# Value products in three passes over two batches, with output weights split ahead

**Trace summary.** The page is one execution under the profiler, slowest core; times in us unless marked ns, Lnnn a source line. Parts: engine busy times, 40 slices in busy tenths (PEclk is TensorE's granted clock), DMA queues, the critical chain, the costliest instruction groups (busy, mean ns, idle before and its releaser), DMA issues.

```text
span 1587.4 us, 18487 instructions
## 1 busy us (share of the span) xinstructions
PE 1564.2 (99%) x7312; PEld 1241.0 (78%) x7312; DVE 850.6 (54%) x1282; ACT 488.1 (31%) x725; POOL 220.4 (14%) x255
## 2 busy tenths in 40 slices
PE   7999999999999999999999999999999999999999
PEld 7965666666588888888888888888888888888887
DVE  5545455545498777987779886753222212222121
ACT  5533223223344423453334442223222101112110
POOL 1333222223212310113002120003000000000000
PEclk9999999999999999999999999999999999999999
DMA  9676766667542553225433353074311493111132
GB/s 359 230 245 229 248 195 222 205 204 232 201 185 92 193 206 113 96 91 190 175 113 113 123 209 130 32 205 171 138 48 47 143 281 120 40 49 46 45 128 86
DMA packets 106084, 245.12 MB, mean 154 GB/s; under 512 B 10000, under 2 KB 44944, under 8 KB 104464
## 3 DMA queue, kind: packets, MB, share of 16 engines
q1 hardware_dynamic: 78704, 157.96, 30.9%
q0 software_dynamic: 22400, 77.61, 12.9%
q10 hardware_dynamic: 4896, 8.39, 1.4%
HBM read 157.91 MB, written 86.02 MB: 154 GB/s over the span
## 4 chain that ended last, share of the span: by engine, by line
PE 95%; DMA 3%; DVE 1%; issue 0%; ACT 0%; SPq 0%; POOL 0%; ACTq 0%; POOLq 0%
PE ps_s L773 11%; PE ps_s L775 11%; PE ps_s L774 11%; PE ps_o L773 10%; PE ps_o L775 10%; PE ps_o L774 10%; PE ps_t L774 3%; PE ps_t L773 3%; PE ps_t L775 3%; PE ps_w L825 3%; PE ps_o L813 3%; PE ps_w L813 2%; PE ps_w L773 2%; PE ps_o L825 2%; PE ps_w L775 2%; PE ps_w L774 2%
## 5 line engine op out<-in xcount | busy, mean ns | idle before, releaser
L773 PE MATMUL ps_o<-v_hi,pt_hi 128*128 128x512 f32 x512 | 205.5, 401 | 1.2 <-DVE v_stage L1298 1.2
L773 PE MATMUL ps_s<-m_hi,x_hi 128*128 128x512 f32 x512 | 200.6, 392 | 0.4 <-DVE m_lo L1273 0.4
L775 PE MATMUL ps_o<-v_hi,pt_lo 128*128 128x512 f32 x512 | 200.1, 391 | 0.0
L775 PE MATMUL ps_s<-m_hi,x_lo 128*128 128x512 f32 x512 | 199.5, 390 | 0.0
L774 PE MATMUL ps_o<-v_lo,pt_hi 128*128 128x512 f32 x512 | 199.5, 390 | 0.0
L774 PE MATMUL ps_s<-m_lo,x_hi 128*128 128x512 f32 x512 | 199.3, 389 | 0.0
L1379 DVE TENSOR_TENSOR w_lo<-w_raw,w_hi 128x1024 fp32r<-128x1024 f32 x32 | 39.2, 1224 | 150.5 <-ACT w_hi L1082 150.5
L773 PEld LDWEIGHTS ps_s<-m_hi,x_hi 128*128 128x128 f32 x512 | 96.1, 188 | 29.9 <-issue 9.7
L775 PEld LDWEIGHTS ps_o<-v_hi,pt_lo 128*128 128x128 f32 x512 | 96.1, 188 | 21.1
L775 PEld LDWEIGHTS ps_s<-m_hi,x_lo 128*128 128x128 f32 x512 | 96.1, 188 | 20.1
L773 PEld LDWEIGHTS ps_o<-v_hi,pt_hi 128*128 128x128 f32 x512 | 96.2, 188 | 20.0 <-issue 2.0
(11 more groups left out here) (159 smaller groups left out, 2839.7 us busy)
## 6 DMA issues: line engine op xcount, KB each, us to landing
v_scratch<-v_stage POOLq DMA_DIRECT2D x96, 256.0 KB, 5.7
m_raw<-m_scratch SPq DMA_DIRECT2D x12, 2048.0 KB, 7.9
v_raw<-v_scratch SPq DMA_DIRECT2D x12, 2048.0 KB, 10.4
w_raw<-w SPq DMA_DIRECT2D x44, 512.0 KB, 3.7
m_scratch<-m_stage POOLq DMA_DIRECT2D x48, 384.0 KB, 5.6
wo_ring<-wo SPq DMA_DIRECT2D x32, 512.0 KB, 5.6
wq_ring<-wq_t SPq DMA_DIRECT2D x24, 512.0 KB, 4.6
wkv_raw<-wkv SPq DMA_DIRECT2D x16, 512.0 KB, 7.4
```

The lines of the kernel that those rows point to most:

```text
L773: pe.matmul(ps, w_hi_ap, m_hi_ap, start=first, stop=False)
L775: return pe.matmul(ps, w_lo_ap, m_hi_ap, start=False, stop=final)
```

**Timings so far.**

| what | value |
|---|---|
| time, median of 3 | 1588.84 us |
| profiled execution, own time / span | 1589.62 / 1587.4 us |
| TensorE matmul busy | 1564.2 us (99%) |
| VectorE / ScalarE / GpSimd busy | 850.6 / 488.1 / 220.4 us |
| granted TensorE clock | 1.0 of full speed |
| chain that ended last | TensorE 95%, DMA 3%, VectorE 1% |
| TensorE waits, first wait for the context | 9.9 us |
| TensorE matmul waits, output weights (wo_ring) | 2.3 us |
| TensorE matmul waits, query weights (wq_ring) | 2.4 us |
| TensorE matmul waits in value turns put down to "issue" | 1.5 us |
| woven parts run | 97 to 432 us of the span |

**Reference program.**

```python
q = (query @ Wq + bq).reshape(B, L, NKV, G, HDIM)
k_, v_ = jnp.split(kv @ Wkv + bkv, 2, axis=-1)
scores = jnp.einsum('blkgd,bmkd->bkglm', q, k) * scale
attn = jax.nn.softmax(scores, axis=-1)
o = jnp.einsum('bkglm,bmkd->blkgd', attn, v).reshape(B, L, NHEAD * HDIM)
return o @ Wo + bo
...
x = x + jnp.tanh(g_xattn[0]) * xattn(_layernorm(x), ctx_4096, ...)
x = x + jnp.tanh(g_ffn[0]) * ffn(_layernorm(x), ...)   # silu(x1) * x2, then w3
```

**Modification.** Value turns: before, a turn is one batch and two heads, each head's values (64 columns) in its own half of the PSUM rows, in float32. After, a turn is one head (`u`) and a pair of batches, 128 columns, in three fp32r passes; there are 128 turns either way. For that the values are split on arrival, and the output weights, loaded one head at a time into a ring of four, are split ahead of each part. In pair 0 one half of the rows is batch 0's and the other batch 1's. Key turns keep their float32 matmuls; all woven key turns are now copied out by VectorE, value turns by ScalarE (in parts without key turns VectorE takes pair 1). Key and value turns alternate within a part; 8 value turns move ahead of step 0. Query weights come in halves into a ring of three; key products are stored turn by turn from a ring of four. The probabilities keep two buffers instead of three. Batch 1 to 3 loads of M and V and the score bias follow the new layout in DRAM.

```diff
-W_RING = 2
-V_SLOTS = 5
-M_SLOTS = 3
+WQ_RING = 3
+WO_RING = 4
+V_SLOTS = 4
+M_SLOTS = 4
 M0_SLOTS = 5
 W12_RING = 3
 RES = 3
 
 
 
-WEAVE = ((0, 8, 0, 8), (0, 8, 0, 8), (10, 4, 10, 4), (12, 4, 0, 4),
+WEAVE = ((2, 6, 2, 6), (2, 6, 2, 6), (8, 4, 8, 4), (8, 4, 0, 4),
          (5, 4, 5, 4), (5, 4, 5, 4), (4, 4, 4, 4), (4, 4, 0, 4),
          (6, 4, 6, 4), (6, 4, 6, 4), (8, 8, 0, 8), (0, 8, 0, 8))
+FIRST_VALUES = 8
...
-    return [("V", sg, k, half, b) for k in range(KC) for half in range(2) for b in range(BATCH)]
+    return [("V", sg, k, half, u, pair) for k in range(KC) for half in range(2) for u in range(2)
+            for pair in range(PAIRS)]
...
+def mixed(some, others):
+
+    out, i = [], 0
+    for n, turn in enumerate(some):
+        while i * len(some) < n * len(others):
+            out.append(others[i])
+            i += 1
+        out += with_bias([turn])
+    return out + others[i:]
...
-            parts[n, part] = with_bias(keys[:m]) + values[:v]
+            parts[n, part] = mixed(keys[:m], values[:v])
...
+FIRST = with_bias(key_turns(0)[:16]) + mixed(key_turns(0)[16:], value_turns(0)[:FIRST_VALUES])
...
 def by_act(turn):
 
-    if turn in WOVEN_AT:
-        return WOVEN_AT[turn] % 2 == 0
-    return turn[0] in ("K", "M", "L1", "L2")
+
+    if turn[0] == "V":
+        return turn not in BY_DVE
+    return turn[0] in ("K", "L1", "L2") or (turn[0] == "M" and turn[1] == 0)
 
 
 def by_dve(turn):
 
-    if turn in WOVEN_AT:
-        return WOVEN_AT[turn] % 2 == 1
+    if turn[0] == "V":
+        return turn in BY_DVE
     return turn[0] in ("C", "M", "L1", "L2", "A", "F")
+
+
+BY_DVE = {turn for part in WOVEN.values() if all(other[0] == "V" for other in part)
+          for turn in part if turn[5] == 1}
...
             def value_product(turn):
-                _, sg, k, half, b = turn
-                unit, g = wo_unit(sg, k, half), value_group(sg, k)
-                if b == 0:
-                    pe.wait_ge(values_in[g % 2], 16 * (g // 2 + 1))
-                    pe.wait_ge(wo_in[unit % W_RING], 16 * (unit // W_RING + 1))
+                _, sg, k, half, u, pair = turn
+                unit, g = wo_unit(sg, k, half, u), value_group(sg, k)
+                pe.wait_ge(values_ready, g + 1)
+                pe.wait_ge(wo_ready, unit + 1)
                 free_bank(turn)
-                for u in range(2):
-                    mm = pe.matmul(on(turn)[u * KEYS:(u + 1) * KEYS, :], values_sb[:, g % 2, b * KEYS:(b + 1) * KEYS],
-                                   wo_ring[:, unit % W_RING, u, :], start=True, stop=True)
-                mm.then_inc(w_ready, 1)
+                both = slice(u, u + 2)
+                three_pass(on(turn)[:, :],
+                           values_hi[:, g % 2, pair, both, :].rearrange("p u m -> p (u m)"),
+                           values_lo[:, g % 2, pair, both, :].rearrange("p u m -> p (u m)"),
+                           wo_hi[unit % WO_RING][:, :], wo_lo[unit % WO_RING][:, :], True, True).then_inc(w_ready, 1)
...
+            def value_product_out(turn):
+                _, sg, k, half, u, pair = turn
+                ps = on(turn)
+                n = v_store(sg, k, half, u, pair)
+                stage = v_stage[n % V_SLOTS]
                 wait_made(act, turn)
-                act.wait_ge(m_ready, (sg - 1) * MP)
-                nc.scalar.activation(m_raw[:, h, 2 * c2:2 * c2 + 2, :], ps[:, :, 0, :], ACT.Copy)
-                free_m_stage(act, n)
-                nc.scalar.activation(m_stage[n % M_SLOTS][:, :, c:c + 2, :].rearrange("p b c m -> p c b m"),
-                                     ps[:, :, 1:BATCH, :], ACT.Copy).then_inc(act_turn, 1)
-
-            def value_product_out(turn):
-                _, sg, k, half, b = turn
-                wait_made(act, turn)
-                if b == 0:
-                    act.wait_ge(v_ready, sg * 4)
-                    to = v_raw[:, k, half * HALF:(half + 1) * HALF]
+                if pair == 0:
+                    own, other = slice(u * KEYS, (u + 1) * KEYS), slice((1 - u) * KEYS, (2 - u) * KEYS)
+                    if sg >= 1:
+                        act.wait_ge(v_ready, sg * 4)
+                    nc.scalar.activation(v_raw[own, k, half * HALF:(half + 1) * HALF], ps[own, :], ACT.Copy)
+                    free_v_stage(act, n)
+                    nc.scalar.activation(stage[other, :], ps[other, :], ACT.Copy).then_inc(act_turn, 1)
                 else:
-                    n = v_store(sg, k, half, b)
                     free_v_stage(act, n)
-                    to = v_stage[n % V_SLOTS][:, :]
-                nc.scalar.activation(to, on(turn)[:, :], ACT.Copy).then_inc(act_turn, 1)
+                    nc.scalar.activation(stage[:, :], ps[:, :], ACT.Copy).then_inc(act_turn, 1)
+
+            def split_values_hi(g):
+                act.wait_ge(values_in[g % 2], 32 * (g // 2 + 1))
+                if g >= 2:
+                    sg, h = divmod((g - 1) * GH - 1, SH)
+                    wait_made(act, ("V", sg, h // 2, 1, 1, PAIRS - 1))
+                nc.scalar.activation(values_hi[:, g % 2, :, :, :], values_raw[:, g % 2, :, :, :], ACT.Copy)\
+                    .then_inc(values_hi_ready, 1)
+
+            def split_wo_hi(unit):
+                act.wait_ge(wo_in[unit % WO_RING], 16 * (unit // WO_RING + 1))
+                if unit >= WO_RING:
+                    pair, u = divmod(unit - WO_RING, 2)
+                    pair, half = divmod(pair, 2)
+                    sg, k = divmod(pair, KC)
+                    wait_made(act, ("V", sg, k, half, u, PAIRS - 1))
+                nc.scalar.activation(wo_hi[unit % WO_RING][:, :], wo_raw[unit % WO_RING][:, :], ACT.Copy)\
+                    .then_inc(wo_hi_ready, 1)
...
+            def split_values_lo(g):
+                dve.wait_ge(values_hi_ready, g + 1)
+                nc.vector.tensor_tensor(values_lo[:, g % 2, :, :, :], values_raw[:, g % 2, :, :, :],
+                                        values_hi[:, g % 2, :, :, :].bitcast(F32), ALU.subtract).then_inc(values_ready, 1)
+
+            def split_wo_lo(unit):
+                s = unit % WO_RING
+                dve.wait_ge(wo_hi_ready, unit + 1)
+                nc.vector.tensor_tensor(wo_lo[s][:, :], wo_raw[s][:, :], wo_hi[s][:, :].bitcast(F32), ALU.subtract)\
+                    .then_inc(wo_ready, 1)
...
+                for unit in wo_units(WOVEN.get((n, 0), ())):
+                    split_wo_hi(unit)
                 products_out(WOVEN.get((n, 0), ()))
...
+                for unit in wo_units(WOVEN.get((n, 0), ())):
+                    split_wo_lo(unit)
                 if n < NS:
                     softmax_start(n)
                 products_out(WOVEN.get((n, 0), ()))
```

More of the change, by code:

```diff
@@ L37 @@
 PASSES = 2
+PAIRS = BATCH // 2
 HALF = 512
@@ L95, in with_bias @@
     return out
+def mixed(some, others):
[6 more added lines that the diff above has]
+    return out + others[i:]
 def woven_parts():
     keys = [turn for sg in range(1, SG) for turn in key_turns(sg)]
-    values = [turn for sg in range(SG) for turn in value_turns(sg)]
+    values = [turn for sg in range(SG) for turn in value_turns(sg)][FIRST_VALUES:]
     parts = {}
@@ L138, in bank_turns @@
     n = 0
-    for turn in FIRST_KEYS:
+    for turn in FIRST:
         put(turn, n % 5)
         n += 1
-        if turn[0] == "M" and turn[2] % 2 == 1 and turn[3] == MC // 2 - 1:
-            for tokens in token_turns("L1", 0, turn[2] // 2):
+        if turn[0] == "M" and turn[2] < T and turn[3] == MC // 2 - 1:
+            for tokens in token_turns("L1", 0, turn[2]):
                 put(tokens, n % 5)
@@ L168, with wo_units @@
 AT = {turn: n for n, turn in enumerate(TURNS)}
[L169 to L174, removed]
 def by_act(turn):
-    if turn in WOVEN_AT:
-        return WOVEN_AT[turn] % 2 == 0
-    return turn[0] in ("K", "M", "L1", "L2")
+    if turn[0] == "V":
+        return turn not in BY_DVE
+    return turn[0] in ("K", "L1", "L2") or (turn[0] == "M" and turn[1] == 0)
 def by_dve(turn):
-    if turn in WOVEN_AT:
-        return WOVEN_AT[turn] % 2 == 1
+    if turn[0] == "V":
+        return turn in BY_DVE
     return turn[0] in ("C", "M", "L1", "L2", "A", "F")
+BY_DVE = {turn for part in WOVEN.values() if all(other[0] == "V" for other in part)
+          for turn in part if turn[5] == 1}
+def wo_units(turns):
+    out = []
+    for turn in turns:
+        if turn[0] == "V" and turn[5] == 0:
+            out.append(((turn[1] * KC + turn[2]) * 2 + turn[3]) * 2 + turn[4])
+    return out
 ACT_TURN, DVE_TURN = {}, {}
@@ L430, in m_store, with v_store, wq_unit, wo_unit @@
         def m_store(sg, h, c2):
+            return ((sg - 1) * SH + h) * (MC // 2) + c2
+        def v_store(sg, k, half, u, pair):
+            return ((sg * KC + k) * 2 + half) * 3 + pair * (1 + u)
+        def wq_unit(sg, h, c2):
             return ((sg - 1) * SH + h) * 2 + c2 // 2
[L434 to L441, removed]
+        WQ_UNITS = (SG - 1) * SH * 2
+        def wo_unit(sg, k, half, u):
```

(211 more changed lines are left out.)

137 lines of the change are left out of this document (77 added, 60 removed).

**Predicted.** The prediction took TensorE, busy 99% of the span at the full granted clock, to bound the kernel. It summed 1588.8 - 21 - 5 + 6 + 9 to about 1578 us, 8 times in 10 between 1567 and 1590 us.

**Outcome.** New time over old: 1.0074, so slower.

The changed kernel takes 1601.49 us (median of 4, 1599.43 to 1602.38) against 1588.96 us before: 12.5 us slower, ratio 1.0074 with a 95% interval of 1.0061 to 1.0086. The profiled execution took 1602.38 us, its span is 1600.6 us.

The account below looks back on a forecast made before the run.

Parts of the forecast that it names:

- Three-pass value turns: Value turns on TensorE: three passes, about 0.70 us instead of 0.86, so about 21 us less over 128 turns.
- Switching between key and value turns: Alternating turns on TensorE: each switch costs about 0.1 us; some 85 instead of about 25 add 6 us.
- Finer rings: TensorE's waits on output and query weights: the finer rings should remove some 5 us of them.
- TensorE waits 2 to 3 us in about five places: At output-weight splits in the first two steps and after steps 1, 5 and 9: TensorE waits, adding 9 us.
- The strongest way to a slower kernel: At all 24 woven parts: TensorE waits one 1.42 us split each, 34 us instead of 9, about 1603 us.

**Why the prediction was wrong.**

Main cause of the measured outcome: the change makes TensorE's work about 21 us shorter, and the other engines no longer keep up with it. What turns this into a kernel slower than before is the staging ring of the value products with four slots of 256 KB, whose stores take 4.6 us to land. ScalarE and VectorE wait 24.3 us in all for a free slot (11.7 and 12.6 us), and with these waits alone taken away, the same bytes still being stored, the kernel took 1590.6 us instead of 1601.5 us. With three slots it took 1611.2 us; no run had the five slots of the kernel before. Without the slot waits the kernel is about level with the one before (1589 us), not faster: the rest of the gain, some 23 us, is taken by the place of the splits and by the loads, splits and waits of the output weights.

The steps of the prediction, one by one:

- *Three-pass value turns take 0.70 us instead of 0.86 us, 21 us over 128 turns.* Right. The trace after shows 0.70 us. With all value stores and all but the first four output-weight loads and splits left out, so that few waits are left, the kernel took 1567.7 us, 21.8 us less than before; smaller gains and losses are in that figure too, so its closeness to 21 is in part luck.
- *Switching between key and value turns costs 0.1 us, 6 us in all.* Wrong, but small: one value turn and two key turns take 2.42 us, the sum of the single ones. The 0.1 us was read where an old value turn of 64 columns stood ahead of a score product (0.96 us to the next start instead of 0.86); in the same trace a key turn ahead of an old value turn shows it too (0.95 us). The prediction carried it over to the new value turns of 128 columns, which do not show it.
- *Finer rings remove about 5 us of waits on weights.* About right: 4.0 of the 4.7 us are gone (2.3 us on loads of output weights, and 2.4 to 0.7 us on query weights), but TensorE now waits for the splits of the output weights instead.
- *TensorE waits 2 to 3 us in about five places, 9 us in all.* This is the step that failed, in size and in what it left out. The first two steps do wait (7.5 us in step 0, 4.3 and 2.1 us in step 1), but the other three places were to be behind steps 1, 5 and 9, where no wait is longer than 1.7 us; the waits came in steps 3, 7 and 11 (5.5, 3.2 and 4.0 us). The distance to the run with few waits left is 33.8 us. The prediction counted the engines' copies and splits, and left out that a copy needs a staging slot, that a slot is held until its store has landed, and that one fewer slot (four instead of five), with one store in three filled in two halves by two turns, now faces a TensorE that makes value turns faster. It also counted on the order to absorb waits, where the order passes them on: the copy waiting for a slot stands ahead of the exponentials, these ahead of the softmax's end, this ahead of the split that TensorE waits for.
- *The strongest way to a slower kernel: 34 us of waits instead of 9, 1603 us.* Its total was met almost exactly, and that is luck, as the mechanism is another: not a short wait at each of the 24 parts but a few long ones, most of them behind a full ring or behind softmax and key splits.

The place of the splits, the second suspect, is a real loss but a hidden one. With the splits moved ahead of the softmax and nothing else changed, the kernel took 1603.1 us, no better: VectorE then stood waiting behind ScalarE, which still waited for a slot, and TensorE waited for its banks. With the value stores left out as well, the early splits brought 1590.2 us down to 1583.0 us. The last 15 us, to 1567.7 us, are the loads, splits and waits of the output weights together; these were not taken apart.

Each long wait costs more than itself. The granted clock fell to half (1.2 GHz) in the 7.5 us wait of step 0 and stayed there for 3 us of work, with three-pass products 0.43 us apart instead of 0.23 us. From 100 to 445 us the mean is 0.96 against 1.00 before, so by estimate about 28 us at half clock (0.04 x 345 / 0.5), part of it idle. TensorE's busy time for the same matmuls is 1547.4 us here and 1539.8 us in the run with few waits left, so the slow clock in work costs some 7.6 us by estimate. The Trainium skill, "TensorE: Matmul & The Clock Gate", section "Part 1: The HAM clock gate", says that an idle array drops to 1.2 GHz and work brings 2.4 GHz back; the trace agrees, with a granted clock of 0.50 behind the 7.5 us wait and 1.00 after 3 us of work. The prediction had no term for this.

One part stays open: from the scores of step 12 on, where no key or value turn is left, the changed kernel needs about 3 us more than before (1158.3 against 1155.2 us to the end), with one wait of 2.6 us on a feed-forward weight split (0.5 us before). In the six other runs of the changed kernel this stretch takes 1156.3 to 1158.5 us, 1.1 to 3.3 us more than before, so some of it stays even with the value stores and nearly all weight splits left out. The new layout of the loads and the smaller number of probability buffers still differ there, and no run took them apart.

**What to carry to other kernels.**

When the engine at 99% is made faster, price the next chain by its slowest resource, and count staging slots as one: a slot is taken from the first copy into it until its store has landed. Here the landing alone took 4.6 us for 256 KB, and a slot filled by two turns was held for 8.4 us, so four slots did not carry a burst of value turns made at 0.70 us each. Look at what stands behind a blocking copy in the same engine's program order: a wait there reaches whoever needs the next instruction, and moving that instruction alone may only pass the wait to another engine. A run that keeps the traffic and drops the wait tells a short ring from a busy queue.

**What the hardware showed beyond the forecast.**

- Three-pass products of 128x512 (0.23 us apart) and plain float32 key turns (0.86 us) can alternate with no cost at the switch: 2.42 us for one of the former kind of turn and two of the latter.
- ScalarE's copy of half the partitions takes as long as that of all: 0.59 us for 64x512 and 0.60 us for 128x512. A value turn that is split by batch between two destinations therefore costs it twice. The Trainium skill, "ScalarE: Activation LUTs", section "What ACT_TABLE_LOAD costs", says that ACTIVATE runs at one element per cycle and lane; the trace agrees in that twice the lanes take the same time (0.59 and 0.60 us).
- With a store's traffic kept and only the wait on it gone, the time was that of no stores at all (1590.6 and 1590.2 us): in this kernel the 25 MB of these stores cost nothing by themselves that the intervals show (ratios 1.0002 to 1.0022 and 0.9994 to 1.0013).
